# First attention of a fused kernel: row maxima kept with their sign and negated four heads at a time, three steps more between scores and transposes

## The chip, the cores and the metric

The kernel runs on one core of a Trainium2 chip, in one launch. The metric is the device time of that launch in microseconds (us), median of several runs.

## The reference

Eight layers follow each other on one 32x32 image with 128 channels: a neighbourhood attention, a routed attention with a 5x5 convolution, an attention within windows of 128 tokens, a mixture of experts, a plain attention and a second mixture. The change concerns the first one, named n0. Each pixel attends, in 8 heads of 16 channels, to the 7x7 pixels around it, with a relative bias:

```
attn = einsum('bnijd,bniajcd->bnijac', q * scale, k_nb)      # 49 neighbours
attn = softmax((attn + bias).reshape(b, nh, h, w, k * k), axis=-1)
out  = einsum('bnijac,bniajcd->bnijd', attn, v_nb)
out  = out @ proj_w.T + proj_b                               # added to x
```

## The kernel before

A tile is 128 pixels (four rows of the image); there are T = 8 tiles. The neighbours of a tile lie in the tile itself and the two beside it, so a head's scores are a block of 128 x 384 (128 x 256 for the first and last tile). A table `tab` holds the bias, and -1e30 where a pixel isn't a neighbour.

Each engine has its program written out by hand, with semaphores between them. In n0 every engine runs the same loop over steps s, and each does what its lags assign to it. HEADS = 64 heads (8 tiles of 8). With N0_EXP, N0_T, N0_V = 2, 5, 7:

- Step s, TensorE (`attention`, helper line 833): scores of head s into one of 4 PSUM banks (N0_S = 4), once the bank is free.
- Step s, VectorE (line 1452): one custom instruction adds the table to the scores, writes them to `arena` in SBUF and accumulates the row's extreme value; a second instruction, the accumulator read, stores that value. Both are counted by `n0_sr`. The first is multiplied by -1, so the stored value is the negated maximum, in `nmx`.
- Step s, ScalarE (line 683): Exp of head s - N0_EXP, in place, with bias `nmx`.
- Step s, TensorE (line 838): two or three transposes of head m = s - N0_T; then ScalarE (odd m) or VectorE (even m, line 1419) copies them to `pT`. There are two banks for them, so the transposes of head m wait for the copy of head m - 2.
- Step s, TensorE, if m = s - N0_V ends a group of four: the product with the values (PV), 16 or 24 small matmuls in the trace for four heads.
- Behind the last PV of a tile, lags of 8 to 14 steps more (O_COPY ... O_ADD): ScalarE copies (line 666), TensorE transposes (916), VectorE normalises (RECIPROCAL 1427, multiply 1428), TensorE transposes back (925), ScalarE copies (660), TensorE projects (833), VectorE adds to x (1439).

GpSimd splits the queries of a tile into heads (line 493), two tiles ahead, when the scores of the tile before last are done. `arena` has three tile buffers, `pT` eight head buffers. When n0 has ended, VectorE computes group statistics (1299 to 1314), and TensorE the projections of the next layer.

Of the kernel before, what the change touches and what calls it, by code (L numbers as in the profile page):

```python
# [5 lines left out]
P = 128  # L6
IMG = 32
T = IMG * IMG // P
# [7 lines left out]
ALU = mybir.AluOpType  # L16
ACT = mybir.ActivationFunctionType
# [3 lines left out]
FMAX = 3.4028234e38  # L21
# [6 lines left out]
LR = 3 * ROWS  # L28
KV = 4
HEADS = T * NH8  # L30
N0_EXP, N0_T, N0_V = 2, 5, 7
N1_EXP, N1_T, N1_V = 2, 5, 7

O_COPY, O_TURN, O_NORM, O_BACK, O_TURNED, O_PROJECT, O_ADD = 8, 9, 10, 11, 12, 13, 14
# [19 lines left out]
def by_act(m, every):  # L54

    return (m % every == every - 1) if every > 0 else (m % -every != -every - 1)
# [10 lines left out]
for _name, _cols in (("n0_q_b", 4), ("n0_k_b", 4), ("n1_q_b", 4), ("n1_k_b", 4), ("L0_conv_proj_b", 1),  # L67
# [44 lines left out]
    "queries_split": [("n0_qm", T), ("n1_qm", T), ("n2_qm", T)],  # L112
    "scores_ps": [("n0_s", HEADS), ("n1_s", HEADS), ("n2_s", T * NH4), ("n3_s", T)],
    "scores_read": [("n0_sr", HEADS), ("n2_sr", T)],
    "row_maxima": [("n1_nmx", HEADS), ("n2_nmx", T), ("n3_nmx", T)],
    "probabilities": [("n0_p", HEADS), ("n1_p", HEADS), ("n2_p", T * NH4), ("n3_p", T)],
    "turned_p_ps": [("n0_pt", HEADS), ("n1_pt", HEADS), ("n2_pt", T), ("n3_pt", 2 * T)],
    "turned_p_act": [("n0_pta", act_copies(HEADS, N0_ACT)), ("n1_pta", act_copies(HEADS, N1_ACT)), ("n2_pta", T), ("n3_pta", T)],
# [34 lines left out]
def build(nc, A, out):  # L153
    with ExitStack() as ctx:
# [5 lines left out]
        def sb(name, shape, dt=F32):  # L160
            return ctx.enter_context(nc.sbuf_tensor(name, shape, dt))
# [3 lines left out]
        def S(name):  # L165

            name = PLACE.get(name, (name, 0))[0]
            if name not in sems:
                sems[name] = ctx.enter_context(nc.semaphore(name))
            return sems[name]  # L170

        def at(name, k):

            return S(name), PLACE.get(name, (name, 0))[1] + k
# [86 lines left out]
        pS = arena[:, 0:4 * HALF].rearrange("p (a k) -> p a k", a=4)  # L261
        pT = sb("pT", [P, 8, HALF])
        oK = sb("oK", [P, 2, P])
        nmx = sb("nmx", [P, 16, 8])
        rs = sb("rs", [P, 2, 8])

# [64 lines left out]
        def col(name, i=0):  # L331
            k = VEC[name][0] + i
            return vcols[:, k:k + 1]
# [10 lines left out]
        def n0_w(m):  # L344
            return P * (n0_hi(m // NH8) - n0_lo(m // NH8))

        def arena_s(t):
            return arena[:, 3072 * (t % 3):3072 * (t % 3) + 3072].rearrange("p (h k) -> p h k", h=NH8)
# [271 lines left out]
        def _(act):  # L620
# [29 lines left out]
            def evac_pT(name, m, w):  # L650

                act.wait_ge(*at(f"{name}_pt", m + 1))
                if m >= 8:
                    act.wait_ge(*at(f"{name}_pv", (m - 8) // 4 + 1))
                act.activation(pT[:, m % 8, 0:w], ps[:, 4 + m % 2, 0:w], ACT.Copy).then_inc(S(f"{name}_pta"), 1)  # L655
# [6 lines left out]
            def output_steps(name, s):  # L662
                t, r = divmod(s - O_COPY, NH8)
                if r == 0 and 0 <= t < T:
                    act.wait_ge(*at(f"{name}_pv", 2 * t + 2))
                    act.activation(vsb[:, :, :], ps[:, 6 + t % 2, 0:2 * P].rearrange("p (a n) -> p a n", a=2),
                                   ACT.Copy).then_inc(S(f"{name}_vc"), 1)
                t, r = divmod(s - O_TURNED, NH8)
                if r == 0 and 0 <= t < T:
                    o_copy(name, t, 6 + t % 2)  # L670
# [6 lines left out]
            for s in range(HEADS + N0_V + 17):  # L677
                n = s - N0_EXP
                if 0 <= n < HEADS:
                    t, h = divmod(n, NH8)  # L680
                    act.wait_ge(*at("n0_sr", n + 1))
                    v = arena_s(t)[:, h, 0:n0_w(n)]
                    act.activation(v, v, ACT.Exp, bias=nmx[:, t, h:h + 1], scale=-1.0).then_inc(S("n0_p"), 1)  # L683
                m = s - N0_T
                if 0 <= m < HEADS and by_act(m, N0_ACT):
                    evac_pT("n0", m, n0_w(m))
                output_steps("n0", s - N0_V)
# [13 lines left out]
            for s in range(HEADS + N1_V + 17):  # L701
                n = s - N1_EXP
                if 0 <= n < HEADS:
                    act.wait_ge(*at("n1_nmx", n + 1))
                    if n >= 8:
                        act.wait_ge(*at("n1_pt", n - 7))
                    act.activation(pS8[:, n % 8, :], ps[:, n % N1_S, :], ACT.Exp,  # L707
                                   bias=nmx[:, n // NH8, n % NH8:n % NH8 + 1]).then_inc(S("n1_p"), 1)
# [10 lines left out]
            for s in range(T + 6):  # L719
                if s < T:  # L720
                    act.wait_ge(*at("n2_nmx", s + 1))
                    for h in range(NH4):
                        v = pS[:, s % 4, P * h:P * h + P]
                        act.activation(v, v, ACT.Exp, bias=nmx[:, s, h:h + 1]).then_inc(S("n2_p"), 1)  # L724
                t = s - 4
                if 0 <= t < T:
                    o_copy("n2", t, 6)
                t = s - 2
# [49 lines left out]
            for s in range(T + 3):  # L778
                if s < T:
                    act.wait_ge(*at("n3_nmx", s + 1))  # L780
                    if s >= 2:
                        act.wait_ge(*at("n3_pt", 2 * (s - 1)))
                    act.activation(pS[:, 2 * (s % 2):2 * (s % 2) + 2, :], ps[:, 2 * (s % 2):2 * (s % 2) + 2, :], ACT.Exp,
                                   bias=nmx[:, s, 0:1]).then_inc(S("n3_p"), 1)
                if s >= 3:
                    o_copy("n3", s - 3, 6 + (s - 3) % 2, U)
                t = s - 1
# [43 lines left out]
        def _(pe):  # L831
# [415 lines left out]
            def m3_combine(part):  # L1247

                for j in range(SC):
                    n = SC * part + j  # L1250
                    i, k = COMBINE[n]
                    g = [k < k1 for _, k1 in TURNS].index(True)
                    pe.wait_ge(*at("m3_high", g + 1))
                    pe.wait_ge(*at("m3_low", g + 1))
                    pe.wait_ge(*at("m3_hotT", n + 1))
                    for a in range(2):
                        ins = mm(ps[:, 3 + i, :], ypart[:, a, k, :], hotT(n), start=k == 0 and a == 0, stop=k == SC - 1 and a == 1)
                    ins.then_inc(S("m3_combined"), 1)
                    if n == 2 * SC - 3:
                        m3_out_turn(0)  # L1260
# [32 lines left out]
        def _(dve):  # L1293
# [120 lines left out]
            def evac_pT(name, m, w):  # L1414

                dve.wait_ge(*at(f"{name}_pt", m + 1))
                if m >= 8:
                    dve.wait_ge(*at(f"{name}_pv", (m - 8) // 4 + 1))
                dve.tensor_copy(pT[:, m % 8, 0:w], ps[:, 4 + m % 2, 0:w]).then_inc(S(f"{name}_ptd"), 1)  # L1419

            def normalise(name, t, bank, nh, hd, step=None):

                step = step or hd + 1
                o = ps[:, bank, 0:nh * step].rearrange("p (h d) -> p h d", h=nh)
                if t >= 2:
                    dve.wait_ge(*at(f"{name}_ot", t - 1))
                link(dve.reciprocal(rs[:, t % 2, 0:nh], o[:, :, hd]))
                dve.tensor_tensor(oK[:, t % 2, 0:nh * hd].rearrange("p (h d) -> p h d", h=nh), o[:, :, 0:hd],  # L1428
                                  rs[:, t % 2, 0:nh].unsqueeze(2).broadcast_to([P, nh, hd]),
                                  ALU.mult).then_inc(S(f"{name}_o"), 1)  # L1430
# [3 lines left out]
            for s in range(HEADS + N0_V + 17):  # L1434
                t, r = divmod(s - N0_V - O_ADD, NH8)
                if r == 0 and 0 <= t < T:
                    dve.wait_ge(*at("n0_proj", t + 1))
                    v = xT[:, P * t:P * t + P]
                    dve.scalar_tensor_tensor(v, ps[:, 6 + t % 2, 0:P], col("L0_conv_proj_b"), v,
                                             ALU.add, ALU.add).then_inc(S("n0_add"), 1)  # L1440
                t, r = divmod(s - N0_V - O_NORM, NH8)
                if r == 0 and 0 <= t < T:
                    dve.wait_ge(*at("n0_vt", t + 1))
                    normalise("n0", t, 6 + t % 2, NH8, HD8, 32)
                if s < HEADS:
                    t, h = divmod(s, NH8)
                    w = n0_w(s)
                    tab = tab_t if t == 0 else tab_b if t == T - 1 else tab_i
                    dve.wait_ge(*at("n0_s", s + 1))
                    if t >= 3 and h == 0:  # L1450
                        dve.wait_ge(*at("n0_pt", NH8 * (t - 2)))
                    dve.tensor_tensor_reduce(arena_s(t)[:, h, 0:w], ps[:, s % 4, 0:w],  # L1452
                                             tab[:, h, :, :].rearrange("p l j -> p (l j)"), -1.0, FMAX,
                                             ALU.add, ALU.min, nmx[:, t, h:h + 1]).then_inc(S("n0_sr"), 1)
                m = s - N0_T
                if 0 <= m < HEADS and not by_act(m, N0_ACT):
                    evac_pT("n0", m, n0_w(m))
# [74 lines left out]
            for s in range(HEADS + N1_V + 17):  # L1532
                t, r = divmod(s + NH8 - 2, NH8)
                if r < KV and 0 < t < T:
                    gather_keys(t, r)
                t, r = divmod(s - N1_V - O_ADD, NH8)
# [11 lines left out]
                t, r = divmod(s - N1_V - O_NORM, NH8)  # L1548
# [43 lines left out]
            for s in range(T + 7):  # L1592
                if s < T:
# [3 lines left out]
                    v = pS[:, s % 4, :].rearrange("p (h k) -> p h k", h=NH4)  # L1597
# [4 lines left out]
                t = s - 6  # L1602
# [3 lines left out]
                t = s - 3  # L1606
# [3 lines left out]
                t = s - 5  # L1610
# [4 lines left out]
                t = s - 6  # L1615
# [86 lines left out]
            for i in range(2):  # L1702
                dve.wait_ge(*at("m2_b2_ps", i + 1))
                v = aK[:, 4 * i:4 * i + 4, :]
# [14 lines left out]
            for s in range(T + 4):  # L1719
# [4 lines left out]
                t = s - 2  # L1724
# [3 lines left out]
                t = s - 1  # L1728
# [5 lines left out]
                t = s - 4  # L1734
# [3 lines left out]
                t = s - 3  # L1738
# [3 lines left out]
                t = s - 4  # L1742
# [60 lines left out]
            for e in range(E):  # L1803
# [7 lines left out]
                if e % 4 == 3:  # L1811

                    v = yT[:, CAP * (e - 3):CAP * (e + 1)].rearrange("p (k c) -> p k c", c=P)
# [79 lines left out]
```

## Time and profile before

| | |
|---|---|
| median of 3 runs | 559.7 us (558.27 to 572.39) |
| the profiled execution's own time | 572.39 us |
| its span, first to last instruction | 570.7 us |
| TensorE busy | 489.1 us (86%) |
| VectorE busy | 355.4 us (62%) |
| ScalarE busy | 251.7 us (44%) |
| GpSimd busy | 155.1 us (27%) |
| mean granted TensorE clock | 0.890 |

The profile shows one execution. Busy shares are averages over the whole kernel; n0's loop fills the time from about 40 to 102 us. The granted clock is a share of 2.4 GHz, so 0.50 is 1.2 GHz.

### The profile page before, as it was taken

To read this page: it belongs to the slowest core of one execution; us is meant where nothing else is said; L and a number is where in the kernel's file an instruction comes from. 1 tells how busy PE (TensorE), PEld (TensorE's weight loads), DVE (VectorE), ACT (ScalarE), POOL (GpSimd) and SP (SyncE) were. 2 spreads that over 40 slices of the span, in tenths; PEclk is the share of its full clock that TensorE was granted. 3 is DMA by queue.
4 is the path that set the end of the run, shared out by engine and by line. 5 is a ranking of instruction groups with operands and counts; after the bars stand their busy time and mean duration, and the time that the engine had idled before them with its cause. 6 is when DMAs were issued, how large, how long until landed. Compare 5 with 4: busy or idle time off the path is not lost.

```text
span 570.7 us, 10130 instructions
## 1 busy us (share of the span) xinstructions
PE 489.1 (86%) x3756; PEld 377.7 (66%) x3756; DVE 355.4 (62%) x877; ACT 251.7 (44%) x471; POOL 155.1 (27%) x191
## 2 busy tenths in 40 slices
PE   5969998595999999985686899999995999966994
PEld 4257776224777678763475789999993477755983
DVE  3898886488867987987566723333226323547376
ACT  0748887162355755561263574445411222320531
POOL 7772243086402332313432321112004000021000
PEclk9988999797899999997798589999997656966999
DMA  7000000000000000060000001112110000000001
GB/s 278 2 2 2 1 3 1 0 2 2 1 1 1 2 3 1 18 279 1 1 2 1 18 1 38 38 38 55 57 38 18 1 0 0 2 1 1 0 1 37
DMA packets 4681, 13.49 MB, mean 24 GB/s; under 512 B 466, under 2 KB 1562, under 8 KB 4250
## 3 DMA queue, kind: packets, MB, share of 16 engines
q1 hardware_dynamic: 4634, 12.86, 6.6%
q8 instruction: 30, 0.49, 0.3%
q14 instruction: 17, 0.14, 0.1%
HBM read 12.34 MB, written 0.52 MB: 23 GB/s over the span
## 4 chain that ended last, share of the span: by engine, by line
PE 69%; DVE 20%; issue 3%; ACT 3%; POOL 2%; DMA 1%; POOLq 0%; DVEq 0%; ACTq 0%
PE ps L833 57%; PE ps L838 10%; DVE fw L1383 3%; DVE tabs L1334 2%; DVE arena L1383 2%; DVE st L1318 1%; POOL rstd L429 1%; DVE kr L1383 1%; DVE pT L1419 1%; DVE tabs L1360 1%; PE ps L925 1%; DMA xT<-in_xT_dram 1%; ACT arena L724 1%; DVE nmx L1601 1%; DVE oK L1428 1%
## 5 line engine op out<-in xcount | busy, mean ns | idle before, releaser
L833 PE MATMUL ps<-kr,qr 128*128 128x512 f32 (+2 forms) x368 | 120.5, 433 | 17.2 <-DVE vaug L1401 10.0
L833 PEld LDWEIGHTS ps<-kr,qr 128*128 128x128 f32 x368 | 73.1, 205 | 36.1 <-issue 16.1
L838 PE MATMUL ps<-ident,arena 128*128 128x128 f32 x538 | 88.2, 286 | 2.6 <-DVE pT L1419 1.7
L838 PEld LDWEIGHTS ps<-ident,arena 128*128 128x128 f32 x538 | 68.6, 147 | 16.8 <-ACT arena L707 2.3
L759 ACT ACTIVATE arena<-ps,first 128x512 f32<-128x512 f32 x64 | 42.7, 689 | 40.2 <-PE ps L833 40.1
L833 PEld LDWEIGHTS ps<-fw,arena 128*128 128x128 f32 x512 | 58.4, 192 | 0.7
L1676 DVE SCALAR_TENSOR_TENSOR aK<-ps,cw,aK 128x128 f32<-128x128 f32 x64 | 18.0, 344 | 65.2 <-PE ps L833 65.2
L833 PE MATMUL ps<-fw,arena 128*128 128x128 f32 x512 | 58.3, 275 | 0.0
L655 ACT ACTIVATE pT<-ps 128x512 f32<-128x512 f32 (+2 forms) x64 | 33.9, 530 | 51.4 <-PE ps L838 50.7
L429 POOL TENSOR_TENSOR rstd<-ve,nhalf 128x4 f32<-128x4 f32 x14 | 14.2, 1015 | 137.0 <-DVE ve L1327 136.8
L707 ACT ACTIVATE arena<-ps,nmx 128x512 f32<-128x512 f32 x64 | 42.4, 688 | 19.3 <-DVE nmx L1554 19.2
L1554 DVE TENSOR_REDUCE nmx<-ps 128x1 f32<-128x512 f32 x64 | 43.4, 679 | 9.0 <-PE ps L833 8.7
L1419 DVE COPY pT<-ps 128x512 f32<-128x512 f32 (+2 forms) x64 | 38.5, 602 | 8.3 <-PE ps L838 8.0
L493 POOL TENSOR_TENSOR qr<-fw,mask 128x1024 fp32r<-128x1024 f32 x16 | 30.4, 1901 | 32.5 <-PE ps L833 30.5
L683 ACT ACTIVATE arena<-arena,nmx 128x384 f32<-128x384 f32 (+1 forms) x64 | 35.2, 581 | 6.8 <-DVE nmx L1452 6.8
L1452 DVE CUSTOM_DVE_ANT_0 arena<-ps,tabs 128x384 f32<-128x384 f32 (+1 forms) x64 | 32.6, 518 | 8.2 <-PE ps L833 8.2
L507 POOL TENSOR_TENSOR tabs<-vaug,ones 128x151 f32<-128x151 f32 x32 | 14.5, 452 | 72.4 <-PE ps L833 42.6
L447 POOL TENSOR_SCALAR pT<-pT 128x512 fp32r<-128x512 f32 x32 | 28.2, 882 | 5.3 <-ACT pT L643 2.8
L838 PE MATMUL ps<-ident,tabs 128*128 128x128 f32 x48 | 11.6, 386 | 18.2 <-DVE tabs L1334 17.6
L833 PEld LDWEIGHTS ps<-tabs,pT 128*128 128x128 f32 x128 | 19.8, 243 | 8.1 <-issue 6.8
L833 PE MATMUL ps<-bT,aT 64*128 64x512 f32 x32 | 22.7, 854 | 0.6 <-DVE tabs L1399 0.6
L1486 DVE CAST kr<-arena 128x512 fp32r x32 | 20.7, 649 | 2.5 <-issue 2.2
(255 smaller groups left out, 869.8 us busy)
## 6 DMA issues: line engine op xcount, KB each, us to landing
fw<-in_m_w_dram SPq DMA_DIRECT2D x2, 2048.0 KB, 11.1
fw<-in_m_w_dram SPq DMA_DIRECT2D x16, 256.0 KB, 3.0
convw<-in_convw_dram SPq DMA_DIRECT2D x1, 1600.0 KB, 10.7
rows<-in_rows_dram SPq DMA_DIRECT2D x1, 584.0 KB, 6.4
xT<-in_xT_dram SPq DMA_DIRECT2D x1, 512.0 KB, 3.7
out_dram<-aK SPq DMA_DIRECT2D x2, 256.0 KB, 2.3
w<-in_w_dram SPq DMA_DIRECT2D x1, 448.0 KB, 7.2
late<-in_late_dram SPq DMA_DIRECT2D x1, 360.0 KB, 11.1
```

The source lines that it names most:

```text
L447: return pool.tensor_scalar(dst, src, 1.0, 0.0, ALU.mult, ALU.add)
L493: pool.tensor_tensor(qr[:, t % 2, :, :].rearrange("p (g a) n -> p g a n", a=2), qst[:, :, P * t:P * t + P].unsqueeze(2).broadcast_to([P, 4 ...
L655: act.activation(pT[:, m % 8, 0:w], ps[:, 4 + m % 2, 0:w], ACT.Copy).then_inc(S(f"{name}_pta"), 1)
L683: act.activation(v, v, ACT.Exp, bias=nmx[:, t, h:h + 1], scale=-1.0).then_inc(S("n0_p"), 1)
L707: act.activation(pS8[:, n % 8, :], ps[:, n % N1_S, :], ACT.Exp, bias=nmx[:, n // NH8, n % NH8:n % NH8 + 1]).then_inc(S("n1_p"), 1)
L759: act.activation(hid(e)[:, c // 2, HALF * (c % 2):HALF * (c % 2) + HALF], ps[:, c % 4, :], func, bias=col("L2_ffn_b1", FC * e + c // 2)).t ...
L833: return pe.matmul(dst, lhsT, rhs, start=start, stop=stop, skip_group_check=True)
L838: ins = pe.transpose(ps[0:rows, bank, cols * j:cols * j + cols], src, ident[0:cols, 0:cols])
L1383: dve.scalar_tensor_tensor(dst[:, g, HALF * i:HALF * i + HALF], pT[:, 4 + v % 4, :], neglo[:, 1 - v % 2:2 - v % 2], pT[:, v % 4, :], ALU.m ...
L1419: dve.tensor_copy(pT[:, m % 8, 0:w], ps[:, 4 + m % 2, 0:w]).then_inc(S(f"{name}_ptd"), 1)
L1452: dve.tensor_tensor_reduce(arena_s(t)[:, h, 0:w], ps[:, s % 4, 0:w], tab[:, h, :, :].rearrange("p l j -> p (l j)"), -1.0, FMAX, ALU.add, A ...
L1554: dve.tensor_reduce(nmx[:, s // NH8, s % NH8:s % NH8 + 1], ps[:, s % N1_S, :], AX.X, ALU.max, negate=True).then_inc(S("n1_nmx"), 1)
```

## The change

Four things are edited together. The custom instruction scales by 1 and takes the maximum, so `arena` holds the scores with their own sign and the accumulator the row's maximum, which goes to a new small tile `mx` (two tile buffers). After every fourth head VectorE waits for its own accumulator read and negates four maxima in one tensor_scalar of 128x4 elements into `nmx` (counted by `n0_nmx`). Exp has no scale, and waits for the negation of its group of four heads. And the lags grow by three: N0_EXP, N0_T, N0_V = 5, 8, 10; the lags behind them are relative to N0_V and move along.

```diff
-N0_EXP, N0_T, N0_V = 2, 5, 7
+N0_EXP, N0_T, N0_V = 5, 8, 10
...
-    "row_maxima": [("n1_nmx", HEADS), ("n2_nmx", T), ("n3_nmx", T)],
+    "row_maxima": [("n0_nmx", 2 * T), ("n1_nmx", HEADS), ("n2_nmx", T), ("n3_nmx", T)],
...
+        mx = sb("mx", [P, 2, 8])
...
-                    act.wait_ge(*at("n0_sr", n + 1))
+                    act.wait_ge(*at("n0_nmx", n // 4 + 1))
                     v = arena_s(t)[:, h, 0:n0_w(n)]
-                    act.activation(v, v, ACT.Exp, bias=nmx[:, t, h:h + 1], scale=-1.0).then_inc(S("n0_p"), 1)
+                    act.activation(v, v, ACT.Exp, bias=nmx[:, t, h:h + 1]).then_inc(S("n0_p"), 1)
...
                     if t >= 3 and h == 0:
                         dve.wait_ge(*at("n0_pt", NH8 * (t - 2)))
+                    if t >= 2 and h == 0:
+                        dve.wait_ge(*at("n0_nmx", 2 * (t - 1)))
                     dve.tensor_tensor_reduce(arena_s(t)[:, h, 0:w], ps[:, s % 4, 0:w],
-                                             tab[:, h, :, :].rearrange("p l j -> p (l j)"), -1.0, FMAX,
-                                             ALU.add, ALU.min, nmx[:, t, h:h + 1]).then_inc(S("n0_sr"), 1)
+                                             tab[:, h, :, :].rearrange("p l j -> p (l j)"), 1.0, -FMAX,
+                                             ALU.add, ALU.max, mx[:, t % 2, h:h + 1]).then_inc(S("n0_sr"), 1)
+                    if h % 4 == 3:
+                        dve.wait_ge(*at("n0_sr", s + 1))
+                        dve.tensor_scalar(nmx[:, t, h - 3:h + 1], mx[:, t % 2, h - 3:h + 1], -1.0, None, ALU.mult).then_inc(S("n0_nmx"), 1)
```

VectorE's queue around one normalisation, before (ISA is the custom instruction, or with 128x1 its accumulator read):

```order
L1419 COPY pT<-ps 128x384
L1452 ISA arena,nmx<-ps,tabs 128x384
L1452 ISA nmx 128x1
L1427 RECIPROCAL rs<-ps 128x8
L1428 TENSOR_TENSOR oK<-ps,rs 128x128
L1452 ISA arena,nmx<-ps,tabs 128x384
```

And the same place after:

```order
L1420 COPY pT<-ps 128x384
L1455 ISA arena,mx<-ps,tabs 128x384
L1455 ISA mx 128x1
L1460 TENSOR_SCALAR nmx<-mx 128x4
L1428 RECIPROCAL rs<-ps 128x8
L1429 TENSOR_TENSOR oK<-ps,rs 128x128
L1455 ISA arena,mx<-ps,tabs 128x384
```

The negation stands between the accumulator read and RECIPROCAL. In the other half of a tile one stands ahead of the add of line 1439.

TensorE's queue at the start of n0, before (line 833 with kr,qr is a score, 838 with arena the transposes of one head, 833 with pT,vaug a PV):

```order
L833 MATMUL ps<-kr,qr 128x256 x6
L838 MATMUL ps<-ident,arena 128x128 x2
L833 MATMUL ps<-kr,qr 128x256
L838 MATMUL ps<-ident,arena 128x128 x2
L833 MATMUL ps<-kr,qr 128x256
L838 MATMUL ps<-ident,arena 128x128 x2
L833 MATMUL ps<-kr,qr 128x384
L838 MATMUL ps<-ident,arena 128x128 x2
```

And after:

```order
L834 MATMUL ps<-kr,qr 128x256 x8
L834 MATMUL ps<-kr,qr 128x384
L839 MATMUL ps<-ident,arena 128x128 x2
L834 MATMUL ps<-kr,qr 128x384
L839 MATMUL ps<-ident,arena 128x128 x2
```

The first transposes now stand behind nine scores and not six, and the first PV behind fourteen and not eleven.

TensorE's queue from the last score of n0 on, before:

```order
L833 MATMUL ps<-kr,qr 128x256
L838 MATMUL ps<-ident,arena 128x128 x2
L916 MATMUL ps<-ident,vsb 128x128 x2
L838 MATMUL ps<-ident,arena 128x128 x4
L925 MATMUL ps<-ident,oK 128x128
L838 MATMUL ps<-ident,arena 128x128 x2
L833 MATMUL ps<-pT,vaug 32x128 x8
```

And after:

```order
L834 MATMUL ps<-kr,qr 128x256
L839 MATMUL ps<-ident,arena 128x128 x7
L834 MATMUL ps<-pT,vaug 32x128 x12
L839 MATMUL ps<-ident,arena 128x128 x2
L917 MATMUL ps<-ident,vsb 128x128 x2
L839 MATMUL ps<-ident,arena 128x128 x4
L926 MATMUL ps<-ident,oK 128x128
L839 MATMUL ps<-ident,arena 128x128 x2
L834 MATMUL ps<-pT,vaug 32x128 x8
```

Seven transposes and a PV have moved behind the last score (a PV that is x8 or x12 in the queue shows as 16 or 24 matmuls in the trace).

## Rows read from the trace of the kernel before

**Rows 1.** The page, part 4: the chain that ended last, by engine.

```profile
PE 69%; DVE 20%; issue 3%; ACT 3%; POOL 2%; DMA 1%; POOLq 0%; DVEq 0%; ACTq 0%
```

**Rows 2.** By stage: stretch, length, busy PE, PEld, DVE, ACT, POOL, clock, DMA.

```profile
36.00:105.00 69.00, 58.18 (x634) 44.94 (x634) 55.42 (x196) 48.59 (x112) 23.92 (x13) 0.94 0.01 2
```

**Rows 3.** Timeline of GpSimd in n0: start, duration, instruction, idle before it.

```profile
65.30 1.90 POOL L493 TENSOR_TENSOR qr<-fw,mask 128x1024 fp32r<-128x1024 f32 x1 [5.64 <-PE ps L833]
```

**Rows 4.** Timeline of VectorE over a tile of n0.

```profile
57.66 0.56 DVE L1452 CUSTOM_DVE_ANT_0 arena<-ps,tabs 128x384 f32<-128x384 f32 x1 [0.25 <-PE ps L833]
...
59.14 0.08 DVE L1452 DVE_READ_ACCUMULATOR2_ANT nmx<- 128x1 f32 x1
59.14 0.20 DVE L1427 RECIPROCAL rs<-ps 128x8 f32<-128x8 f32 x1
59.38 0.29 DVE L1428 TENSOR_TENSOR oK<-ps,rs 128x128 f32<-128x128 f32 x1
...
61.76 0.56 DVE L1452 CUSTOM_DVE_ANT_0 arena<-ps,tabs 128x384 f32<-128x384 f32 x1 [0.68 <-PE ps L833]
...
63.18 0.08 DVE L1452 DVE_READ_ACCUMULATOR2_ANT nmx<- 128x1 f32 x1
```

**Rows 5.** Timeline of TensorE over the same tile.

```profile
59.72 0.33 PE L925 MATMUL ps<-ident,oK 128*128 128x128 f32 x1 [0.27 <-DVE oK L1428]
...
60.07 0.49 PE L838 MATMUL ps<-ident,arena 128*128 128x128 f32 x3
60.49 0.86 PE L833 MATMUL ps<-pT,vaug 128*32 128x128 f32 x24
```

**Rows 6.** Waits from 40 to 110 us: who for whom, in total, times, longest.

```profile
ACT arena L683 <- DVE nmx L1452: 6.8, 1, 6.8
```

**Rows 7.** Timeline of ScalarE over the same tile.

```profile
63.23 1.11 ACT L683 ACTIVATE arena<-arena,nmx 128x384 f32<-128x384 f32 x2
```

**Rows 8.** The 128x4 tensor_scalar of line 1327: ns shortest, median, longest.

```profile
L1327 DVE TENSOR_SCALAR ve<-mv x14: 169/169/170, 221.5 to 504.4; 128x4 f32<-128x4 f32 x14
```

**Rows 9.** Timeline of VectorE in the second layer, a small instruction and its successor.

```profile
245.97 0.16 DVE L1324 BATCH_NORM_AGGREGATE mv<-st 128x2 f32<-128x6 f32 x1
246.05 0.66 DVE L1554 TENSOR_REDUCE nmx<-ps 128x1 f32<-128x512 f32 x1
```

**Rows 10.** By microsecond, columns as in rows 2; the granted clock is third last.

```profile
45.00:46.00 1.00, 1.00 (x9) 0.61 (x8) 1.00 (x4) 0.88 (x2) 0.25 (x1) 0.55 0.00 0
...
104.00:105.00 1.00, 0.43 (x2) 0.44 (x2) 0.44 (x3) 0.00 (x0) 0.00 (x0) 0.50 0.00 0
```

**Rows 11.** Timeline of all engines at the start of n0's loop.

```profile
41.21 0.42 DVE L1452 CUSTOM_DVE_ANT_0 arena<-ps,tabs 128x256 f32<-128x256 f32 x1
...
41.55 0.42 DVE L1452 CUSTOM_DVE_ANT_0 arena<-ps,tabs 128x256 f32<-128x256 f32 x1
...
42.01 0.56 PE L833 MATMUL ps<-kr,qr 128*128 128x256 f32 x1
...
42.65 0.56 PE L833 MATMUL ps<-kr,qr 128*128 128x256 f32 x1
...
45.97 0.38 PEld L833 LDWEIGHTS ps<-pT,vaug 128*32 128x32 f32 x16 [0.32 <-DVE pT L1419]
...
46.54 0.45 PE L833 MATMUL ps<-kr,qr 128*128 128x384 f32 x1
...
47.02 0.56 DVE L1452 CUSTOM_DVE_ANT_0 arena<-ps,tabs 128x384 f32<-128x384 f32 x1 [0.74 <-PE ps L833]
```

**Rows 12.** Timeline of TensorE from the scores of head 63 on.

```profile
94.42 0.39 PE L833 MATMUL ps<-kr,qr 128*128 128x256 f32 x1
...
95.27 0.90 PE L838 MATMUL ps<-ident,arena 128*128 128x128 f32 x4
...
98.60 0.64 PE L833 MATMUL ps<-pT,vaug 128*32 128x128 f32 x16 [0.57 <-ACT pT L655]
```

**Rows 13.** Timeline of TensorE, the first products behind n0.

```profile
107.63 6.93 PE L833 MATMUL ps<-nT,w 128*128 128x512 f32 x12 [2.47 <-DVE nT L1314]
```

## The prediction

> **What bounds the kernel now.** I read the page first, then the stage that the change touches, then the two ends of that stage. The chain that ended last is mostly TensorE work [rows 1], but that is a share over stages with different limits and can't price an edit in one of them. The table by stage [rows 2] places it: the first attention (n0) lies in the stretch from 36 to 105 us, where TensorE, VectorE and ScalarE are busy 58.2, 55.4 and 48.6 of 69 us. No engine is full; the three turn round in one loop, and what counts is the loop.
>
> One turn of the loop is one tile of eight heads. GpSimd has one job for each tile, which starts when a tile's last scores are done: 1.90 us of it and 5.64 us idle before the next [rows 3] make 7.54 us for a tile. Step s is the s-th pass of the loops, and head s is scored in step s.
>
> A tile falls into two halves of four steps, each with one product with the values (PV, 24 small matmuls) at its end. In the half that holds the normalisation, VectorE's last piece before TensorE can go on is the multiply of line 1428, at 59.38 for 0.29 us, behind a table add, its accumulator read and RECIPROCAL [rows 4]. TensorE's transpose of line 925 starts at 59.72, idle before it for that multiply; scores, transposes (60.07) and PV (60.49) follow [rows 5], and only at 61.76 can VectorE go on, 0.68 us idle for the scores behind the PV [rows 4]. So this half is a chain through both engines, and all that VectorE does before the multiply lengthens it. In the other half, which ended before 57.66, VectorE idled 0.25 us for the scores [rows 4]: TensorE's share ended last there, and VectorE has 0.25 us to spare. ScalarE waits for a maximum once, for 6.8 us, at the start of n0 [rows 6], and never inside the loop.
>
> **The change, part by part.**
>
> *Edits with one answer.* Scale 1 and max in place of -1 and min is the same custom instruction on the same shapes, and Exp without a scale of -1 the same activation: 0. The added wait for the maxima of tile t-2 is for something done eight steps earlier: 0. The old wait ahead of a tile's arena stays met: tile t-3's last transposes now come in step 8t-9 and not 8t-12, still nine steps ahead of the write.
>
> *(a) Sixteen negations on VectorE.* Each is a 128x4 tensor_scalar behind a wait for VectorE's own accumulator read. No such pair stands in the trace, so I put it together. The read takes 0.08 us, and now nothing may start beside it, while today RECIPROCAL starts in the same instant as the read, at 59.14 [rows 4]. The hand-over to a dependent instruction is 0.04 us: RECIPROCAL of 0.20 us at 59.14, multiply at 59.38 [rows 4]. The 128x4 tensor_scalar lasts 0.17 us [rows 8], but an independent successor need not wait for its end: behind the 0.16 us aggregate at 245.97 the next instruction starts 0.08 us later [rows 9]. So 0.08 + 0.04 + 0.09 = 0.21 us each. Bounds: 0.09 us if nothing is held, 0.29 us if the successor waits for the whole 0.17. I take 0.21, since each of its pieces is a row of VectorE.
>
> The Trainium skill would price it lower. "VectorE: DVE Perf Modes", section "The DRAIN you can't avoid", says that a semaphore behind every op costs nothing extra, and "Vector Engine (DVE) Microarchitecture Reference", section 5.2, gives about 75 ns fixed plus 1.04 ns per column, an estimate of 0.08 us for this op. The trace speaks against the first here, as the read is hidden today and a wait exposes it [rows 4]. By the pages' price the sum below would be 0.8 us smaller.
>
> Where do they fall? A negation ends steps 3, 7, 11, ..., 63. The normalisation of tile t opens step 8t+20, so the negations of steps 19, 27, 35, 43, 51 and 59 stand between table add and RECIPROCAL, on the chain of the half just read. Six times 0.21 = **+1.3 us**. In the other half (23, 31, ..., 63, six of them) each takes 0.21 of the 0.25 us to spare: 0, and up to 0.29 each, 1.7 us, if that cover is gone. The four of steps 3 to 15 are in (b). Queued behind a negation on VectorE are the next table add and COPY, and for these wait a score bank and the transposes two steps on.
>
> *(b) The start.* Transposes begin at step 8 and not 5, PVs at step 13 and not 10. TensorE's granted clock is at the lower level, 1.2 GHz, until almost 46 us (0.55 in the microsecond from 45, TensorE busy all of it) [rows 10]. There a step of score and transposes takes 0.64 us (42.01 to 42.65), while VectorE's table adds follow each other in 0.34 us (41.21, 41.55) [rows 11]. So steps 5 to 7 run at VectorE's pace: three times 0.30 saved = 0.9 us, less two negations in front of step 8 (0.42): 0.5. By step 18 the new kernel has also done one PV fewer: 0.32 us of waiting and 0.57 of work before the next scores (46.54) [rows 11], 0.9 us on TensorE. VectorE gains none of that, but idles 0.74 us right behind this PV, before 47.02 [rows 11], so 0.7 of it is real. 0.5 + 0.7 makes **-1.2 us**. If the negations cost nothing in this stretch it is -2.0; if VectorE's pace sets all of it, 0.
>
> *(c) The end.* What the start saves, the end pays, without cover. In the new order, behind the last scores stand seven transposes and a PV of 24 matmuls, ahead of the place that the old kernel has right behind its last scores. Three at full width take 0.49 us [rows 5], the four of the narrower last tile 0.90 (at 95.27) [rows 12], the PV 0.86 and the wait ahead of it and the hand-over behind it 0.2 (59.72 to 61.76 holds such a PV with its neighbours) [rows 4, 5]: 0.49 + 0.90 + 1.06 = **+2.4 us**. No table adds are left to hide it. Lower bound 1.4, the PV hidden in waits such as the 0.57 us before 98.60 [rows 12]; upper 3.5, if ScalarE's last four exponentials, which now all wait for the maximum of head 63, trail by two of their 0.55 us (half of 1.11) [rows 7]; the last is wanted eight steps on, so I expect it not to.
>
> *(d) What follows.* The chain passes from n0's last add through the group statistics to the first products at 107.63 [rows 13], and nothing there waits for a DMA or a long job of GpSimd, so the delay goes through to the end.
>
> Sum: 1.3 - 1.2 + 2.4 = **+2.5 us**. Against the profiled execution, whose own time was 572.4 us (span 570.7), that is 574.9. The median of the runs shown is 559.7, the profiled run being the longest of the three. n0's loop is short and the term is made of its rows, so it carries over: 559.7 + 2.5 = **562.2 us**, +0.4%.
>
> **The rivals.**
>
> *The group wait stalls ScalarE (slower).* Exp of four heads now waits for one negation. For head 4k that comes in step 4k+3, and ScalarE wants it in step 4k+5, the same two steps as before; the other three heads have more. ScalarE starts the second Exp of the pair at 63.23 at about 63.78 [rows 7], and the read that it needs, at 63.18, ends at 63.26 [rows 4]; with 0.21 on top that is 63.47, 0.3 us in time. If those 0.3 us don't hold, the transposes come late by half an Exp pair and a hand-over in each half: 0.7 x 16 = 11.2 us, 571 us. It decides where the negation is later than twice my price.
>
> *The start pays for the end (no change).* (b) is -2.0, (c) 1.4 and (a) at 0.09 is 0.5: -0.1, 559.6 us. For it: the loop's work on TensorE is the same in sum. Against it: VectorE's pace at the start is a row, and so is the end's lack of other work.
>
> *Both halves pay.* The 0.25 us to spare vanishes: (a) becomes 12 x 0.29 = 3.5, (b) about -0.5, (c) 3.5, together +6.5, 566.2 us.
>
> *The clock falls elsewhere.* Behind n0, TensorE is granted 0.50 in the microsecond from 104 [rows 10], before the products at 107.63. If the shifted idling leaves the clock up there, about 3 us of products take half: -1.5, so 560.7 us.
>
> **How the numbers follow.** My forecast 0.62; start pays for end 0.13; both halves 0.13; group wait 0.05; clock 0.07, inside the range. The terms at their ends run from -0.1 to +6.5. With the spread between the two lower runs shown (558.3 and 559.7) below, I take 558.2 to 567.0. A measurement of this kernel tells about 2% (11 us) from no change: faster 0.02, same 0.93, slower 0.05, the last being the group wait.
>
> **What the profile after would show.** Right: sixteen 128x4 operations of 0.17 us, each with the next instruction 0.2 us behind the start of the read; a tile period of 7.7 to 7.8 us; the scores of head 63 near 94.4 us as before (94.42 [rows 12]), and 6.6 us from there to the last PV in place of 4.2; n0's last add 2 to 3 us later. Wrong: ScalarE idle for maxima inside the loop, a period unchanged, or the last PV less than a microsecond later. Whatever moves a layer behind n0 would make the number wrong though every step holds.

## The result

The changed kernel takes 574.1 us (median of 6 runs) against 559.6 before; the ratio is 1.0261, with a 95% interval of 1.0241 to 1.0281. By the ratio that is 14.6 us more, where 2.5 were forecast, and outside the range of 558.2 to 567.0. Both profiled executions are ones in which a late layer (n3) ran 15 us longer at TensorE's lower clock, so the two profiles can be laid side by side, while the comparisons of times leave such executions out.

Nearly all of it arises in n0. From the first table add to the group statistics behind n0 the profile before has 61.9 us, the one after 75.9 us: 14.0 us more. Timelines of VectorE, before and after:

```profile
40.51 0.42 DVE L1452 CUSTOM_DVE_ANT_0 arena<-ps,tabs 128x256 f32<-128x256 f32 x1 [0.81 <-PE ps L833]
...
102.41 1.42 DVE L1299 BATCH_NORM_STATS2 st<-xT 128x6 f32<-128x512 f32 x2
```

```profile
39.95 0.42 DVE L1455 CUSTOM_DVE_ANT_0 arena<-ps,tabs 128x256 f32<-128x256 f32 x1 [0.81 <-PE ps L834]
...
115.87 1.42 DVE L1300 BATCH_NORM_STATS2 st<-xT 128x6 f32<-128x512 f32 x2
```

The rows after that answer to [rows 3] come first, GpSimd's timeline in n0:

```profile
65.84 1.90 POOL L494 TENSOR_TENSOR qr<-fw,mask 128x1024 fp32r<-128x1024 f32 x1 [6.70 <-PE ps L834]
...
83.06 1.90 POOL L494 TENSOR_TENSOR qr<-fw,mask 128x1024 fp32r<-128x1024 f32 x1 [6.71 <-PE ps L834]
85.03 6.98 POOL L539 TENSOR_TENSOR convw_low<-convw,convw_high 128x3200 fp32r<-128x3200 f32 x1
```

A tile takes 8.6 us (6.70 + 1.90), not 7.54. The negations themselves, in the view of their line (ns shortest, median, longest; who waited for them):

```profile
L1460 DVE TENSOR_SCALAR nmx<-mx x16: 170/596/3937, 41.4 to 105.7; 128x4 f32<-128x4 f32 x16
...
  ACT arena L684: 16.8, 10
```

Eight of the sixteen last 0.17 us, as priced. The other eight last 1.02 to 3.94 us, 12.2 us together, where the eight short ones take 1.4. GpSimd runs beside each long one: its query job beside the six of steps 7, 15, ..., 47 (1.02 to 1.24 us), its long subtraction beside that of step 51 (3.94), a memset beside the last (1.23). The timeline of VectorE in the half of a tile that holds the add, against [rows 4]; ScalarE and TensorE stand below it:

```profile
66.41 0.08 DVE L1455 DVE_READ_ACCUMULATOR2_ANT mx<- 128x1 f32 x1
66.53 1.24 DVE L1460 TENSOR_SCALAR nmx<-mx 128x4 f32<-128x4 f32 x1
67.68 0.34 DVE L1440 SCALAR_TENSOR_TENSOR xT<-ps,first,xT 128x128 f32<-128x128 f32 x1
...
67.80 0.62 ACT L684 ACTIVATE arena<-arena,nmx 128x384 f32<-128x384 f32 x1 [0.74 <-DVE nmx L1460]
...
68.41 0.55 DVE L1420 COPY pT<-ps 128x384 f32<-128x384 f32 x1
...
69.11 0.52 PE L839 MATMUL ps<-ident,arena 128*128 128x128 f32 x3 [0.73 <-DVE pT L1420]
```

The negation begins 0.12 us behind the read and its successor begins 1.15 us behind it. What it waited for isn't in a releaser column, since no semaphore is involved. It is in the ends: GpSimd's query job of 1.90 us from 65.84 ends at 67.74, the negation at 66.53 + 1.24 = 67.77. The longest is the same with GpSimd's long subtraction, which ends at 85.03 + 6.98 = 92.01; the negation ends at 88.10 + 3.94 = 92.04:

```profile
88.10 3.94 DVE L1460 TENSOR_SCALAR nmx<-mx 128x4 f32<-128x4 f32 x1
91.95 0.20 DVE L1428 RECIPROCAL rs<-ps 128x8 f32<-128x8 f32 x1
```

TensorE waits for the multiply behind it, and then runs at 1.2 GHz (timeline of TensorE; table by two microseconds, granted clock third last):

```profile
92.53 0.47 PE L926 MATMUL ps<-ident,oK 128*128 128x128 f32 x1 [4.24 <-DVE oK L1429]
```

```profile
88.00:90.00 2.00, 0.29 (x3) 0.05 (x1) 1.97 (x3) 0.81 (x2) 2.00 (x1) 1.00 0.00 0
90.00:92.00 2.00, 0.00 (x0) 0.00 (x0) 2.00 (x2) 0.00 (x0) 2.00 (x1) 0.97 0.00 0
92.00:94.00 2.00, 1.47 (x9) 1.07 (x13) 1.90 (x8) 0.61 (x1) 0.01 (x1) 0.50 0.04 8
```

From this comes the shared port theory, which the experiments below test: a VectorE instruction that uses a second SBUF port can't run while a GpSimd instruction holds it, and a 128x4 tensor_scalar in float32 from SBUF to SBUF is one. Its rivals are the lags (start and end of the stage cost more than thought) and the wait itself (any small instruction behind the accumulator read stalls).

### The profile page after: what moved, and what is told of

Same layout as the page of the kernel before. It is cut to its first block, busy times and chain, and to the rows that moved or that the text cites. A ratio compares the mean times of both kernels' runs of the same rounds, so it can differ in the third digit from the quotient of the medians.

```text
span 585.8 us, 10147 instructions
## 1 busy us (share of the span) xinstructions
PE 491.7 (84%) x3756; PEld 379.3 (65%) x3756; DVE 367.5 (63%) x893; ACT 252.2 (43%) x471; POOL 156.4 (27%) x191
## 4 chain that ended last, share of the span: by engine, by line
PE 63%; DVE 23%; issue 5%; ACT 4%; POOL 3%; DMA 1%; POOLq 0%; DVEq 0%; ACTq 0%
PE ps L834 53%; PE ps L839 8%; DVE arena L1455 3%; DVE fw L1384 2%; DVE tabs L1335 2%; DVE arena L1384 1%; DVE kr L1384 1%; DVE pT L1420 1%; DVE st L1319 1%; POOL pT L448 1%; POOL rstd L430 1%; DVE tabs L1361 1%; PE ps L926 1%; DVE oK L1429 1%; ACT arena L725 1%
## 5 line engine op out<-in xcount | busy, mean ns | idle before, releaser
L684 ACT ACTIVATE arena<-arena,nmx 128x384 f32<-128x384 f32 (+1 forms) x64 | 36.2, 582 | 16.8 <-DVE nmx L1460 16.8
L1728 DVE TENSOR_REDUCE nmx<-ps 128x1 f32<-128x1024 f32 x8 | 9.8, 1225 | 19.5 <-PE ps L834 19.5
```

Source lines behind the costliest of these rows:

```text
L684: act.activation(v, v, ACT.Exp, bias=nmx[:, t, h:h + 1]).then_inc(S("n0_p"), 1)
```

## The experiments

### The negation in another form

```diff
-dve.tensor_scalar(nmx[:, t, h - 3:h + 1], mx[:, t % 2, h - 3:h + 1], -1.0, None, ALU.mult)
+dve.tensor_reduce(nmx[:, t, h - 3:h + 1], mx[:, t % 2, h - 3:h + 1].unsqueeze(2), AX.X, ALU.max, negate=True)
```

> The changed kernel with one instruction in another form: each of the sixteen negations is a tensor_reduce (max over an axis of one element, negated) and not a tensor_scalar; same place, same wait, same 128x4 elements. Shared port theory (a float32 tensor_scalar from SBUF to SBUF on VectorE can't run while GpSimd's instruction runs, and a reduction can): all sixteen last 0.17 to 0.25 us, none 1.0 us or more, the time is 561 to 563.5 us. Lag theory (the three more steps of lag cost the time): no change against the changed kernel, 573 to 575 us. Wait theory (any dependent small instruction behind the accumulator read stalls): long ones stay at the same steps, 573 to 575 us.

Measured: ratio to the kernel before 1.0042 (1.0009 to 1.0075), +2.3 us. All sixteen last 0.16 us, and a tile takes 7.72 to 7.76 us between GpSimd's jobs. The view of the line of the negations:

```profile
L1460 DVE TENSOR_REDUCE nmx<-mx x16: 157/157/159, 41.5 to 95.3; 128x4 f32<-128x4 f32 x16
```

VectorE's timeline, in the half with the normalisation and in the other half, where GpSimd's job runs (64.17 to 66.07):

```profile
60.51 0.08 DVE L1455 DVE_READ_ACCUMULATOR2_ANT mx<- 128x1 f32 x1
60.63 0.16 DVE L1460 TENSOR_REDUCE nmx<-mx 128x4 f32<-128x4 f32 x1
60.70 0.20 DVE L1428 RECIPROCAL rs<-ps 128x8 f32<-128x8 f32 x1
...
64.86 0.16 DVE L1460 TENSOR_REDUCE nmx<-mx 128x4 f32<-128x4 f32 x1
64.93 0.34 DVE L1440 SCALAR_TENSOR_TENSOR xT<-ps,first,xT 128x128 f32<-128x128 f32 x1
```

```profile
64.17 1.90 POOL L494 TENSOR_TENSOR qr<-fw,mask 128x1024 fp32r<-128x1024 f32 x1 [5.83 <-PE ps L834]
```

Place, wait, size and lags are those of the changed kernel; only the form differs, and 12 of its 14.6 us are gone. The wait theory and the lag theory fall.

### The lags alone

```diff
-N0_EXP, N0_T, N0_V = 2, 5, 7
+N0_EXP, N0_T, N0_V = 5, 8, 10
```

> The kernel before with the lags 5, 8, 10 and nothing else: no negations. Shared port theory: only what start and end of the stage cost, which the prediction put at +1.2 us: 560 to 562 us. Lag theory: most of the 14.5 us, 570 us or more.

Measured: ratio 1.0022 (1.0005 to 1.0039), +1.2 us. The lag theory falls here as well. That this is just the +1.2 of (b) and (c) is luck: the -1.2 of (b) counts four negations that this run doesn't have, and without them the prediction has -2.0, so +0.4 in all, which the interval also holds. A tile takes 7.55 us (timeline of GpSimd; the job before begins at 62.55), so the lags change nothing inside the loop:

```profile
70.09 1.90 POOL L493 TENSOR_TENSOR qr<-fw,mask 128x1024 fp32r<-128x1024 f32 x1 [5.65 <-PE ps L833]
```

### The tensor_scalar alone

In the kernel before, behind every fourth accumulator read, with a wait for that read; `spare` is read by nobody:

```diff
+dve.tensor_scalar(spare[:, t % 2, h - 3:h + 1], nmx[:, t, h - 3:h + 1], -1.0, None, ALU.mult)
```

> The kernel before, lags 2, 5, 7, with sixteen extra tensor_scalar of 128x4 elements into a tile that nobody reads, each behind the accumulator read of every fourth head; nothing waits for their result. Shared port theory: those behind the last head of a tile run into GpSimd's job for the queries and last about 1.2 us, one runs into the 7 us subtraction of line 538; 568 to 573 us. Lag theory: 560 to 563 us.

Measured: ratio 1.0264 (1.0155 to 1.0372), with three times of 572.8 to 576.1 us. Two of the three lie above my range, by up to 3 us, but the interval is wide and reaches into it. Eight of the sixteen are long: five of 1.43 us, and 1.36, 3.02 and 1.23. The view of their line names nobody who waited for them:

```profile
L1460 DVE TENSOR_SCALAR spare<-nmx x16: 170/700/3016, 41.5 to 109.6; 128x4 f32<-128x4 f32 x16
```

So what costs is that VectorE's queue stands still, and neither the changed Exp wait nor the lags are needed for the loss.

### GpSimd's long instruction in five pieces

The changed kernel, with line 538's subtraction over `k:k + 5` of the 25 taps in a loop of five, and TensorE waiting for all five.

> The changed kernel with GpSimd's one subtraction of 128x3200 elements (7 us) cut into five of 128x640. Shared port theory, with the port held for one instruction at a time: the negation that lasted 3.94 us behind it lasts 1.6 us or less, TensorE isn't idle for 4 us there and its granted clock doesn't fall to 0.50 from 92 to 98 us; 568 to 571 us. If the port is held by a queue of instructions and not by one: the long one stays at 3 to 4 us and the time at 573 to 575 us. Lag theory: no change, 573 to 575 us.

Measured: ratio 1.0176 (1.0147 to 1.0206), 569.3 us. The long negation is 1.53 us. The pieces are 1.56 us each (median), queued back to back:

```profile
86.85 7.62 POOL L540 TENSOR_TENSOR convw_low<-convw,convw_high 128x640 fp32r<-128x640 f32 x5
...
89.92 1.53 DVE L1461 TENSOR_SCALAR nmx<-mx 128x4 f32<-128x4 f32 x1
```

So VectorE gets in between two instructions of GpSimd, and is held by one and not by a queue. Against the changed kernel this is 0.8% or 4.8 us. From GpSimd's last query job to the last table add, so behind the start with its different clocks, the two profiles have 17.4 us (84.88 to 102.25) and 22.2 us (83.06 to 105.27). Of these 4.8 us the negation itself is 2.4. The other 2.4 go with the clock, as an estimate: from 88 to 106 us it is granted 1.00 here, and in the changed kernel 0.50 from 92 to 98 us.

### The negation as a tensor_tensor

```diff
-dve.tensor_scalar(nmx[:, t, h - 3:h + 1], mx[:, t % 2, h - 3:h + 1], -1.0, None, ALU.mult)
+dve.tensor_tensor(nmx[:, t, h - 3:h + 1], zero4[:, :], mx[:, t % 2, h - 3:h + 1], ALU.subtract)
```

> The changed kernel with each negation as a tensor_tensor (a tile of zeros minus the maxima; both inputs in SBUF) and not a tensor_scalar. If only the tensor_scalar's fast mode takes the shared port, all sixteen last about 0.2 us and the time is 561 to 563.5 us. If a second SBUF input takes the port as well, those beside GpSimd's queries (about 1.2 us) and beside the 7 us subtraction (3 to 4 us) stay long, but the last one, beside a memset that reads nothing, is short; 571 to 575 us. I give the second 0.6.

Measured: ratio 1.0252 (1.0234 to 1.0271). Seven are long, 1.09 to 1.36 us beside the queries and 3.98 beside the subtraction. The last, which lasted 1.23 us as a tensor_scalar, is short here. Timelines of both engines at that place, first in this run, then in the changed kernel:

```profile
106.71 0.16 DVE L1462 TENSOR_TENSOR nmx<-zero,mx 128x4 f32<-128x4 f32 x1
106.74 1.18 POOL L543 MEMSET tabs<- 128x1296 f32 x1 [12.87 <-DVE mx L1457]
```

```profile
105.72 1.23 DVE L1460 TENSOR_SCALAR nmx<-mx 128x4 f32<-128x4 f32 x1
```

So the tensor_tensor with both inputs in SBUF is held up beside GpSimd's tensor_tensors, which read SBUF (1.23 us), and not beside a memset, which only writes it (0.16 us); the tensor_scalar is held up beside both. For the memset each rests on one negation of a run, the last.

### The same tensor_scalar, with GpSimd behind it

```diff
                     if t >= 2:
                         pool.wait_ge(*at(f"{name}_s", NH8 * (t - 1)))
+                        if name == "n0":
+                            pool.wait_ge(*at("n0_nmx", 2 * (t - 1)))
```

> The changed kernel with its tensor_scalar, and GpSimd's query job of a tile waiting for the second negation of that tile and not only for its scores. Shared port theory, in which the one that starts first keeps the port: the negations are short except the one or two beside the 7 us subtraction that stands behind the last query job; 566 to 570 us. If any GpSimd work nearby slows VectorE whoever starts first: 573 us or more.

Measured: ratio 1.0178 (1.0152 to 1.0203), from runs of 568.2 and 569.5 us. Fourteen of the sixteen last 0.17 us. Left are the last one beside the memset (1.23) and one beside the subtraction, which began earlier inside it than in the changed kernel and lasted 5.81 us (83.76 to 89.57; GpSimd 82.58 to 89.55).

In the next run the subtraction waits too:

```diff
             pool.wait_ge(*at("conv_w_high", 1))
+            pool.wait_ge(*at("n0_nmx", 2 * T))
```

> As the run before, and the 7 us subtraction waits for the last negation of the stage. Shared port theory: sixteen short negations of 0.17 us in the unchanged tensor_scalar form, 561 to 563.5 us, the same as with the reduction. If the form itself is slow on VectorE: 570 us or more.

Measured: all sixteen 0.17 us in the unchanged tensor_scalar form, as the view of their line has it:

```profile
L1463 DVE TENSOR_SCALAR nmx<-mx x16: 170/170/172, 42.0 to 95.1; 128x4 f32<-128x4 f32 x16
```

n0's stretch from first table add to group statistics is 64.1 us (40.53 to 104.66), where the reduction has 64.8 (39.95 to 104.75) and the changed kernel 75.9. The time, 561.4 us, is that of a single run, so it has no interval. The form isn't slow: meeting GpSimd is.

### n0's output steps later

The prediction read the half with the normalisation as a chain through the multiply. If that is so, TensorE's transpose back, one step later, doesn't wait for it.

```diff
-O_COPY, O_TURN, O_NORM, O_BACK, O_TURNED, O_PROJECT, O_ADD = 8, 9, 10, 11, 12, 13, 14
+O_COPY, O_TURN, O_NORM, O_BACK, O_TURNED, O_PROJECT, O_ADD = 8, 9, 10, 12, 13, 14, 15
```

> The kernel before with the transpose back and the three steps behind it one step later (lags 12, 13, 14, 15 in place of 11, 12, 13, 14), in the first two attention layers. TensorE then no longer stands still for the multiply of the normalisation in one half of each tile (0.27 us idle and the whole of VectorE's share of that chain). If that half is a chain through both engines, as the prediction read it, a tile takes 7.1 to 7.3 us and the kernel 556 to 558.5 us. If VectorE or the scores' banks bound it anyway: no change, 559 to 560 us.

Measured: ratio 1.0067 (1.0049 to 1.0085), 3.7 us slower, where 1 to 3 us faster were expected. The half in question became 0.54 us shorter (VectorE's waits for scores end at 57.03 and 60.59, 3.56 us apart, and before at 57.66 and 61.76), but the other grew by 0.8, since the projection now stands right behind ScalarE's copy and waits for it:

```profile
62.13 0.49 PE L833 MATMUL ps<-oT,first 128*128 128x128 f32 x2 [0.75 <-ACT oT L660]
```

And the second layer, which shares these lags, has its 64 reductions spread over 110.3 us and not 106.5. So the next one moves n0 alone, and the projection and add by two steps (12, 13, 15, 16).

> The kernel before with four of n0's output steps later and the second layer left alone: transpose back and its copy by one step (12, 13 in place of 11, 12), projection and add by two (15, 16 in place of 13, 14). The run with all of them one later showed the half with the normalisation shorter by 0.5 us and the other longer by 0.8, since the projection then waited 0.75 us for ScalarE's copy, and the second layer longer by some 3.7 us. Chain theory (the multiply is what the first half waits for, and moving work off that wait pays): a tile takes 7.0 to 7.2 us, not 7.53; 555.5 to 558 us. Rival (each half is bound by copies and banks as well): 559 us or more.

> The same kernel as the run with n0's output steps later (12, 13, 15, 16), once more, since all six of its runs had a mean granted clock of 0.887 where the others have 0.90 to 0.91. Its trace showed n0's last scores 2.0 us earlier than before. Chain theory: 556 to 558 us, 0.3 to 0.6% faster than before. If the slow clock belongs to this kernel's own timing, not to the run: 570 us or more again.

> The changed kernel with the negation as a reduction and n0's output steps later as in the run beside it. Chain theory: the negation in front of RECIPROCAL is no longer on the path, so its 0.2 us in each tile are free, and the distance to the run beside it is only what the larger lags cost at the ends, 1.0 to 1.5 us. Rival (VectorE's own work bounds the loop once the chain is opened): the distance is 3 us or more, sixteen times 0.2 us plus the ends.

Measured: a tile takes 5.40 + 1.89 = 7.29 us, not 7.54 (timeline of GpSimd, repeated run):

```profile
78.44 1.89 POOL L494 TENSOR_TENSOR qr<-fw,mask 128x1024 fp32r<-128x1024 f32 x1 [5.40 <-PE ps L834]
```

n0's stretch is 61.2 and 60.6 us in the two runs, against 61.9. The first run's total ratio was 1.0219 (1.0170 to 1.0267), with a mean clock of 0.882 to 0.887 in its six executions. Its profile has the loss in n3, whose eight tiles spread over 45.3 us at a granted clock of 0.64, and n0 is faster in it. Repeated, the ratio is 0.998 (0.9954 to 1.0006), not clear of no change. The tile gained 0.25 us, less than the 0.3 to 0.5 that I expected, so the chain through the multiply is only a part of what sets the pace of that half. No version here is faster than the kernel before clear of noise.

Together with the reduction and the large lags the later output steps give 0.9977 (0.9942 to 1.0012): level with the kernel before, and 2.8% faster than the changed one. A tile takes 7.30 us in it (timeline of GpSimd; the job before begins at 62.44), as in the version without negations:

```profile
69.74 1.90 POOL L495 TENSOR_TENSOR qr<-fw,mask 128x1024 fp32r<-128x1024 f32 x1 [5.40 <-PE ps L835]
```

So the negations are free inside the loop once the transpose back no longer waits for the multiply, where with the old output steps they cost 0.2 us for each tile (7.74 with the reduction, 7.55 with the lags alone). This bears out the prediction in that one negation of each tile lies on the chain. By n0's stretch this version has 62.5 us, 1.3 to 1.9 more than the two runs without negations; how much of that is the lags and how much the clock at the start is open.

## Why the prediction was wrong

- **(a) The sixteen negations: the step that failed.** It said "So 0.08 + 0.04 + 0.09 = 0.21 us each. Bounds: 0.09 us [...] 0.29 us". The sum of pieces was right where the negation meets no GpSimd work: in the reduction's timeline the read is at 60.51 and RECIPROCAL at 60.70, 0.19 us. The bounds were wrong, as they came from VectorE's rows alone. Six of the negations end steps 7, 15, ..., 47, and there GpSimd's query job has just been released by the same scores. For each of these tiles a negation of 1.02 to 1.24 us stood where the prediction had 0 ("the other half"), up to 0.29 at worst; the one of step 51, on the chain, took 3.94. In place of +1.3 us in all stood about 13 (1.0261 less the lags' 1.0022 is 2.4% or 13.4 us).

  The reduction's profile begins at 39.95 like the one after, and its stretch is 11.1 us shorter (64.8, not 75.9). Of this 3.4 us are the four tiles from 48.66 to 83.06 (8.60 us each, not 7.74) and 7.1 the part from GpSimd's last query job to the last table add, in which two negations lasted 4.9 us longer and the clock fell; 0.7 are the end, where the last one meets the memset.
- The trace before had rows that speak. Everything that VectorE ran in n0's loop reads PSUM, and nothing in the loop is held: the table adds last 0.41 to 0.56 us. But just behind n0 one tensor_scalar from SBUF to SBUF on 16 elements lasts 0.71 us, beside GpSimd, where one on 64 elements (line 1752) lasts 0.19 (timeline before; the GpSimd row is two instructions of 1.28 us, the first ending at 116.80, the tensor_scalar at 116.83):

```profile
115.52 2.52 POOL L549 TENSOR_TENSOR tabs<-bT,cT 128x512 f32<-128x512 f32 x2 [9.07 <-ACT cT L628]
116.12 0.71 DVE L1471 TENSOR_SCALAR loc<-loc 128x16 f32<-128x16 f32 x1
```

  And line 1334, a tensor_scalar from SBUF to SBUF too, has a longest of 1.42 us over a median of 0.34. Four of its instances take 3.24 us beside two tensor_tensors of GpSimd, where the four before them take 1.11 us, so the kernel before already pays for such a meeting (the view of the line; timelines of both engines):

```profile
L1334 DVE TENSOR_SCALAR tabs<-aK,mv,rstd x32: 313/342/1416, 251.8 to 506.6; 128x128 f32<-128x128 f32 x32
```

```profile
432.22 1.11 DVE L1334 TENSOR_SCALAR tabs<-aK,mv,rstd 128x128 f32<-128x128 f32 x4
...
433.49 3.24 DVE L1334 TENSOR_SCALAR tabs<-aK,mv,rstd 128x128 f32<-128x128 f32 x4 [0.16 <-POOL rstd L429]
433.54 1.27 POOL L604 TENSOR_TENSOR aK<-aK,rows 128x512 f32<-128x512 f32 x1
434.88 1.26 POOL L605 TENSOR_TENSOR aK<-aK,tabs 128x512 f32<-128x512 f32 x1
```

  I took the price from line 1327's fourteen instances [rows 8], all of 0.17 us.
- The Trainium skill states the rule that was missing: "SBUF — State Buffer", section "Who interferes with whom", has VectorE and GpSimd share a pair of ports, held by an instruction for its whole length; a tensor_scalar in a two-port mode takes the pair, a tensor_tensor with both inputs in SBUF only meets GpSimd's reads, and a tensor_reduce on trn2 never contends. The runs agree with all three: 1.24, 1.23 and 0.16 us at the same place, and beside the memset 1.23 us for the tensor_scalar and 0.16 for the tensor_tensor. The price of 0.08 us that the prediction worked out from the Trainium skill, an estimate, is too low here even without a collision: a tile with one negation on its chain takes 0.2 us more (7.74, not 7.55), as priced from the rows.
- **(b) and (c), start and end.** The profile of the run in which all of GpSimd's work waits for the negations, with all sixteen short, can be laid on the one before: n0 begins at 40.5 us in both, and the clock is 0.50 until almost 46 us in both. Timelines of VectorE: the last table add before (the group statistics follow at 102.41), then both in that run.

```profile
94.84 0.42 DVE L1452 CUSTOM_DVE_ANT_0 arena<-ps,tabs 128x256 f32<-128x256 f32 x1 [0.68 <-PE ps L833]
```

```profile
94.64 0.42 DVE L1458 CUSTOM_DVE_ANT_0 arena<-ps,tabs 128x256 f32<-128x256 f32 x1
...
104.66 1.42 DVE L1303 BATCH_NORM_STATS2 st<-xT 128x6 f32<-128x512 f32 x2
```

  The part up to the last table add is 0.2 us shorter, where (a) and (b) had +0.1 together, and the end 2.4 us longer (10.02, not 7.57), where (c) had +2.4. So both held, (b) only as a sum with the short negations. In the reduction's run, the score of head 63 is at 94.28 and the last PV at 100.93, 6.65 us, for which the text had 6.6:

```profile
94.28 0.37 PE L834 MATMUL ps<-kr,qr 128*128 128x256 f32 x1
...
100.93 0.64 PE L834 MATMUL ps<-pT,vaug 128*32 128x128 f32 x16 [0.57 <-ACT pT L656]
```

- **The sum of (a) to (c)** is what the changed kernel costs without the collision: +2.5 forecast, +2.3 measured with the reduction (0.5 to 4.2).
- **The group wait (0.05, 571 us)** came nearest in time, and its mark is in the profile: ScalarE idles for the negation ten times, 16.8 us, where before it did so once [rows 6]; 8.0 us of it are still the first. But it isn't the cause: the negation was late because it lasted six times my price, and TensorE's transposes then waited for VectorE's COPY (0.73 us before 69.11), which no Exp delays. With the tensor_scalar alone and no Exp waiting for it, the ratio was 1.0264, as large as the changed kernel's 1.0261.
- **The clock.** The prediction looked for it behind n0. It fell inside n0 as well, to 0.50 at 92 us, behind a stop of 4.24 us that the long collision made, and in the run with the collision of 5.81 us behind one of 6.10 us.

## What to carry to other kernels

A small instruction isn't priced by its size but by what it may meet. Before one is put on VectorE, look in the trace for every VectorE row of that operation with its operands in the same memories, of any size, and see whether its longest is far above its median (1.42 over 0.34 us on line 1334). Look also at what GpSimd runs at the place where the new one goes. If the two meet, take a form that isn't held (here the reduction), or let GpSimd's work wait for it. A long GpSimd instruction beside a chain is best cut into pieces (4.8 us here) or moved out of it.

## What the runs showed of the hardware

- Which of the two is held doesn't follow strictly from the starts in the trace: the tensor_scalar at 105.72 was held to 106.95 by a memset whose record begins at 105.75.
- TensorE's clock rises at the start of n0 at different times in different executions: it is granted 0.50 until 45.9 us in the profile before, until 44 in the one after, until 50 in the run with GpSimd's instruction in pieces. GpSimd's job for the same tile begins at 48.66 in the second of these and at 50.47 in the third, and up to there the two kernels are the same. So stretches of two profiles from n0's start on tell nothing below one or two microseconds, unless the clock rose at the same time in both.
- In n3, eight tiles spread over 45.3 us in the profiles of before and after, and over 30.4 in the run with the lags alone. TensorE is busy nearly all of both (45.3 and 29.6 us) with the same 169 matmuls, at a granted clock of 0.64 and of 1.00. The clock is the likely cause of the difference, and what decides between the two is open. The views of the line of n3's reduction, before, then lags alone:

```profile
L1722 DVE TENSOR_REDUCE nmx<-ps x8: 1223/1225/1225, 446.6 to 491.9; 128x1 f32<-128x1024 f32 x8
```

```profile
L1722 DVE TENSOR_REDUCE nmx<-ps x8: 1224/1224/1225, 448.4 to 478.8; 128x1 f32<-128x1024 f32 x8
```
